# Attention steps: a score pair moved ahead of V's first piece on TensorE

### What is the reference?

```python
xn = _layernorm(x)                      # x: 2 x 1024 x 256
Q = (xn @ W_q) -> 16 heads of 16;  K, V = (xn @ W_k), (xn @ W_v) -> 4 heads of 16, tiled 4 times
scores = einsum('bhqd,bhkd->bhqk', rope(Q), rope(K_rep)) / HEAD_DIM ** 0.5
weights = softmax(scores)               # over 1024 keys
out = einsum('bhqk,bhkd->bhqd', weights, V_rep)
x = x + out @ W_o + experts(xn)         # 8 experts of 256 x 256, the top 2 of each token
```

### Which lines change?

In ordinary steps the first piece of V's product (128 columns) is issued behind the pair that holds the high keys' product, and no longer ahead of it. The pair with the low keys' product follows it.

```diff
             def values_between(q, kv, p, kt, s, u, score):
 
-                values(p, kt, s, u, slice(0, P))
                 scores(q, kv, p, kt + 1, s + 1, 1, None, (0,))
                 score_high(*score)
+                values(p, kt, s, u, slice(0, P))
                 score_low(*score)
                 scores(q, kv, p, kt + 1, s + 1, 1, None, (1,))
                 values(p, kt, s, u, slice(P, HALF))
```

### What does the profiler show before the change?

How to read it: one execution, slowest core, us unless ns; L and a number is a source line. 1 busy time by engine, 2 the same in 40 slices (tenths; PEclk the granted TensorE clock), 3 DMA queues, 4 the chain that set the end, 5 groups by cost and what they waited for, 6 DMA issues and landing times.

```text
span 501.3 us, 10995 instructions
## 1 busy us (share of the span) xinstructions
PE 491.1 (98%) x3952; PEld 267.6 (53%) x3952; DVE 371.5 (74%) x870; ACT 407.4 (81%) x551; POOL 172.6 (34%) x214
## 2 busy tenths in 40 slices
PE   8999999999999999999999999999999999999997
PEld 8836999888888633433333334333333343334433
DVE  4683867977876578788888887888888888883113
ACT  2646767665665699999999999999999999997682
POOL 5007677544520002241561426423444225400000
PEclk9999999999999999999999999999999999999999
DMA  8992467755473222123133024013223212001101
GB/s 286 371 311 61 116 206 234 208 167 156 126 210 86 65 71 81 43 61 95 41 89 101 24 71 142 24 49 103 66 63 92 81 44 65 24 3 33 43 33 63
DMA packets 41428, 52.76 MB, mean 105 GB/s; under 512 B 9792, under 2 KB 27584, under 8 KB 41376
## 3 DMA queue, kind: packets, MB, share of 16 engines
q1 hardware_dynamic: 29152, 34.36, 22.9%
q0 software_dynamic: 3408, 9.31, 7.0%
q10 hardware_dynamic: 8816, 8.40, 5.0%
HBM read 36.18 MB, written 15.60 MB: 103 GB/s over the span
## 4 chain that ended last, share of the span: by engine, by line
PE 93%; ACT 3%; DVE 2%; DMA 1%; issue 1%; DVEq 0%; ACTq 0%
PE bank L1351 28%; PE bank L1341 16%; PE bank L1281 13%; PE bank L1220 9%; PE bank L1291 7%; PE bank L1237 4%; PE bank L1396 3%; PE bank L1181 3%; PE bank L1273 2%; PE bank L1259 2%; ACT xn_t L730 2%; PE bank L1337 2%; PE bank L1170 1%; DMA xs<-in_L_attn_x 1%; PE bank L1185 1%
## 5 line engine op out<-in xcount | busy, mean ns | idle before, releaser
L779 ACT ACTIVATE big<-bank 128x1024 f32<-128x1024 f32 x256 | 247.9, 1024 | 10.2 <-PE bank L1341 10.2
L1351 PE MATMUL bank<-big,v_st 128*32 128x384 f32 (+2 forms) x1696 | 154.3, 436 | 0.0
L1341 PE MATMUL bank<-qs,kb 64*128 64x512 f32 x512 | 134.6, 421 | 0.7 <-ACT big L779 0.7
L991 DVE TENSOR_REDUCE mx<-bank 128x1 f32<-128x512 f32 x128 | 88.0, 687 | 29.1 <-PE bank L1230 24.6
L986 DVE TENSOR_REDUCE mx<-bank 128x1 f32<-128x512 f32 x128 | 87.8, 686 | 15.7 <-PE bank L1222 11.5
L730 ACT ACTIVATE xn_t<-bank 128x512 f32<-128x512 f32 x128 | 76.5, 598 | 22.1 <-PE bank L1259 14.4
L997 DVE CUSTOM_DVE_ANT_0 xn_t<-bank,xn_t 128x512 f32<-128x512 f32 x128 | 87.3, 682 | 0.0
L1341 PEld LDWEIGHTS bank<-qs,kb 64*128 64x128 f32 x512 | 64.0, 184 | 33.9 <-issue 16.7
L1281 PE MATMUL bank<-xn,work 128*128 128x128 f32 x624 | 76.0, 275 | 0.0
L1281 PEld LDWEIGHTS bank<-xn,work 128*128 128x128 f32 x624 | 72.9, 192 | 0.6 <-issue 0.5
L1351 PEld LDWEIGHTS bank<-big,v_st 128*32 128x32 f32 x1696 | 33.4, 108 | 69.3 <-issue 36.1
(11 more groups left out here) (149 smaller groups left out, 535.7 us busy)
## 6 DMA issues: line engine op xcount, KB each, us to landing
qs<-q_hl SPq DMA_DIRECT2D x64, 128.0 KB, 2.8
rows_out<-xn ACTq DMA_DIRECT2D x37, 128.0 KB, 2.6
ka<-k_hl SPq DMA_DIRECT2D x64, 64.0 KB
kb<-k_hl SPq DMA_DIRECT2D x64, 64.0 KB
xs<-in_L_attn_x SPq DMA_DIRECT2D x4, 512.0 KB, 6.2
big<-in_L_ffn_Wg SPq DMA_DIRECT2D x16, 128.0 KB, 7.0
big<-in_L_ffn_Wu SPq DMA_DIRECT2D x16, 128.0 KB, 7.0
big<-in_L_ffn_Wd SPq DMA_DIRECT2D x16, 128.0 KB, 6.9
```

What stands on the lines that cost most here:

```text
L779: act.activation(probs[kt % 2][:, 2 * j:2 * j + 2, :].rearrange("p r q -> p (r q)"), st_ps[j][:, :], ACT.Exp, scale=1.0 / math.sqrt(HD)).t ...
L991: nc.vector.reduce_max(mx[h][:, STEPS + k, 1:2], max_bank(v, i), axis=X_AXIS).then_inc(mx_taken, 1)
L1341: last = mm(out[i], kb[p][half[i], kt // QT, keys], qs[q][half[i], j, :], start=False, stop=True, skip_group_check=kt > 0)
L1351: last = mm(o_ps[32 * r:32 * (r + 1), columns], v_st[p][:, key_block(kt), :], probs[kt % 2][:, r, columns], start=(kt == 0 and columns.sta ...
```

### How long did it take before?

| | |
|---|---|
| median of three runs | 502.75 us (502.55 to 502.79) |
| profiled execution: its time, its span | 503.21 us, 501.3 us |
| PE busy (matmul) | 491.1 us, 98% |
| ACT busy | 407.4 us, 81% |
| DVE busy | 371.5 us, 74% |
| exponentials (128x1024) | 256, 1024 ns each |
| granted TensorE clock | 9 of 10 or more in each of 40 slices, 1.0 in the mean |
| two exponentials start | at 341.64 and again at 344.11 us |

### What happened to the run time?

Slower: a run takes 1.4% more time than it did.

The changed kernel takes 509.62 us (509.57 to 509.9, 6 runs), the kernel before 502.58 us beside it: ratio 1.014, 95% interval 1.0127 to 1.0153. The change costs 7.0 us. The profiled execution took 509.57 us with a span of 507.6 us, 6.3 us more than the 501.3 before.

A forecast was written before the change was run, and what follows sets the result against it. TensorE was taken to set the pace, its own sum unchanged at 2.46 us a step. The exponentials' wait added 84 x 0.035 = 2.9 us at most, some 60% taken as 1.7, for 504.4 us, range 502.2 to 506.4.

The forecast's parts named there:

- The step that failed: In ordinary steps VectorE gets the high keys' product about 0.3 us earlier, but TensorE doesn't wait for it: no gain.
- The exponentials' wait: High pair's first product waits for the second exponential, 0.07 us late; about 0.035 us a step, 2.9 us at most.
- The discount to 1.7: Some 60% of the 2.9 us over 84 ordinary steps, since the signal's 0.05 was an estimate: 1.7 us.
- TensorE's own sum: In an ordinary step the high and low pairs swap prices, 0.45 and 0.23, and TensorE's work stays 2.46 us.
- The other side: Score buffers freed earlier during VectorE's transposes save TensorE 0.02 us in 84 steps: 501.1 us; faster by over 0.2%, chance 0.12.

### Why the prediction missed

The kernel got 7.0 us slower (502.58 to 509.62 us); the forecast was 504.4 us, at most 506.4. One whole term was missing, the larger one: the direction was forecast right, but from the smaller of two causes.

A few words for what follows. Attention runs in 14 halves with the pairs, each of 8 steps (kt = 0 to 7), and the changed order stands in the steps kt = 1 to 6. The "high pair" is the second buffer's first score product together with the high keys' product; ahead of it stand the products of the first buffer, and V's first piece (128 columns) stood between them before.

**The main cause, which the prediction did not have.** The high keys' product waits in every step for VectorE's maximum of the low keys' product of the step before. At kt = 1 that maximum is late, because VectorE transposes the output and inverts and splits maxima ahead of it. With V's first piece ahead of the pair, TensorE had 0.29 us of room there. With the pair ahead there is none: the maximum ends 0.39 us behind the start of the first buffer's products, the pair's load starts 0.45 behind that start, and V's first piece 0.87 behind it in place of 0.56. The step went from 2.46 to 2.77 us in 13 halves: 4.0 of the 7.0 us. With the new order at kt = 1 alone the kernel took 4.06 us more than before (507.19 against 503.13). With that maximum taken ahead of VectorE's reciprocal and split of the maxima, so that it ends 0.04 us before the first buffer's products start, the changed kernel's step fell back to 2.46 us and the kernel to 506.61 us, 3.5 over the kernel before (503.13). The same move on VectorE in the old order gave nothing (503.26 against 503.27).

**The step that failed** was "VectorE gets the high keys' product about 0.3 us earlier, but it isn't what TensorE waits for here, so this buys nothing". It looked at what the moved pair gives to VectorE, not at what the pair itself takes from it, so VectorE's maximum had no term in the sum. And it took one step in the middle of a half (kt = 4) to stand for all 84. In that step of the old order the maximum ended 0.63 us ahead of the pair (343.47 to 344.10); at kt = 1 it was 0.29.

**The exponentials' wait: right mechanism, other shape.** The prediction said that the high pair's first product can't overwrite what the second exponential still reads, that its full load of 0.18 us comes behind the release, about 0.07 us late, and that the loop closes over two periods: 0.035 us a step, 2.9 us at most, of which 1.7 were taken. The wait is there, about 0.08 us, and it falls in every second step (2.55, 2.47, 2.54, 2.47), which is what a loop closed over two periods would give; the mean is 0.04. It cost 2.3 us in place, by the lengths of the steps, and 3.1 us, counted in the same way, when the kt = 1 wait was taken away. The discount to 1.7 had no row behind it. A second exponential of 896 columns in place of 1024, in all halves but the first, took most of this wait away: the changed kernel took 506.91 us (against 503.13), and the kernel before with the same exponential 503.0, the same within noise.

The two waits are the whole loss: with the maximum early and the exponential short at once, the changed kernel took 502.91 us against 503.27 for the kernel before, ratio 0.9993 (0.9983 to 1.0002).

The Trainium skill, "TensorE: Matmul & The Clock Gate", section "Step-by-step: what each phase is for", says that TensorE can pull a weight load ahead of running matmuls, if the row groups don't conflict or the load goes to the background buffer, while the matmuls keep program order. The trace agrees: with its release in time the high pair's load stands at 338.05 us under products that began at 337.98, its own matmul follows at 338.22, and V's piece comes 0.56 us behind the products. Released late by VectorE, the load stands at 340.10, 0.45 us behind the products' start, and V's piece comes after 0.87.

**TensorE's own sum** held: the prices 0.45 and 0.23 swap (0.42 and 0.23 in the changed kernel), and most steps without waits take 2.46 us in either order. The step that the prediction read is one of the longer ones, 2.49 us (343.08 to 345.57).

**The other side**, a gain of 0.02 us a step from score buffers that come free earlier, isn't seen: no step of the changed kernel is shorter than 2.45 us.

What stays open: the profiled spans differ by 6.3 us, the medians by 7.0. The kernel before had a profiled execution 0.6 us above its median of 502.58, which covers this difference, but not why it varies.

### What carries over to other kernels?

When an instruction moves ahead, list every wait that it carries itself, and read the room of each one in the tightest step of the loop, not in a typical one: a piece of work without those waits in front of it (here V's, 0.36 us) may be what hides them. Look first at steps behind which another engine has once-per-block work. Where two engines have nearly the same period, a small new wait can show as every second step longer, so measure the steps one by one before dividing the loss evenly. The waits of one loop can also hide each other: with the late maximum in place the exponentials made two steps of a half late, and with it taken away three.

### What did the runs show of the hardware?

A weight load has room only up to a point. In the ordinary steps of the new order, V's first piece started 0.55 to 0.57 us behind the first buffer's products while the high pair's load started up to 0.13 us behind them. Where the load was released later, V's piece started 0.42 to 0.44 us behind the load, whichever engine released it: 0.64 to 0.66 for loads at 0.22 (exponentials), 0.86 to 0.88 for loads at 0.44 and 0.45 (VectorE's maximum).

The start of the matmul in the trace doesn't show this. V's piece follows the high pair's matmul by 0.31 us (342.67 to 342.98) where the load was done early, and by 0.42 us where load and matmul are recorded as beginning together (340.10 to 340.52; 345.12 to 345.54). In the last of these the matmul begins 0.24 us behind the products, as in a step without a wait, and V's piece is still 0.1 us late. So the load's start, and not the matmul's, tells what a late release costs. The prediction's way of counting, from the release through the whole load of 0.18 us, came to 0.07 us, near the 0.08 that a late step lost.
